# Stacked keys and first queries straight from TensorE, one 308-column scan matmul, expert tiles in three stages

### What does this kernel compute?

```python
# x (2, 512, 128), ctx (2, 154, 96); 16 heads of 8 columns; all float32
x = x + tanh(g_xattn[0]) * mlp(attention(layernorm(x), ctx))      # 128 -> 256 (relu) -> 128
x = x + tanh(g_ffn[0]) * swiglu(layernorm(x))                     # int weights / 127, hidden 384
x = x + tanh(g_xattn[1]) * (attention(layernorm(x), ctx) @ Wo + bo)   # scores clipped at 10000
logits = layernorm(x) @ Ws + bs                                   # 8 experts
w, idx = top_k(logits, 2); w = softmax(w)
y = sum over the 2 experts of w * ((silu(xt @ Wg[e]) * (xt @ Wu[e])) @ Wd[e])   # hidden 344
x = x + tanh(g_ffn[1]) * y
```

### What was edited?

The context matmul of layer 0 now produces each unit's keys three times over, in the three groups of 32 partitions, and ScalarE and VectorE write the high and low parts in place; the queries of the first unit of each layer come the same way from an extra 96-column projection. The other units' queries are still moved by DMA, now one group of four heads at a time. Loads with 97 rows are split into 96 and 1. The stacked keys lie with 154 columns a head, so that a scan is one matmul of 308 columns. Query scaling moves to ScalarE. The transposes of an expert tile's hidden rows come three tiles after its gathered rows' transpose instead of two, with a third buffer.

```diff
-EXPERTS = 21.55
+EXPERTS = 22.2
-FETCH, TURN_T, DOWN, SEND = -4.0, 0.8, 1.2, 2.2
+FETCH, TURN_T, DOWN, SEND = -4.0, 0.5, 2.75, 3.5
...
-    put(-50, ("norm", 0, 0), ("keys", 0), ("normed", 0, 0), ("turn", 0, 0), ("query", 0, 0))
+    put(-50, ("norm", 0, 0), ("keys0", 0), ("normed", 0, 0), ("stack", 0, 0), ("turn", 0, 0), ("query0", 0),
+        ("query", 0, 0))
+    put(-35, *[("keys0", j) for j in range(1, J)], every=0.3)
...
-            sp.dma_start(wk[:, :, :], a["wk"]).then_inc(ld_ctx, 16)
+            sp.dma_start(wk0[0:C, :], a["wk0"][0:C]).then_inc(ld_ctx, 16)
+            sp.dma_start(wk0[C:C + 1, :], a["wk0"][C:C + 1]).then_inc(ld_ctx, 16)
...
-                    for r, src in enumerate((qk_hi, qk_lo, qk_hi)):
-                        sp.dma_start(q_st[l][32 * r:32 * r + 32, b, :, :].bitcast(F32), src[:, b, :])\
-                            .then_inc(q_in[l * B + b], 16)
+                    for j in range(J):
+                        for r, src in enumerate((qk_hi, qk_lo, qk_hi)):
+                            if b or j:
+                                sp.dma_start(q_st[l][32 * r:32 * r + 32, b, j, :].bitcast(F32),
+                                             src[32 * j:32 * j + 32, b, :]).then_inc(q_in[l * B + b][j], 16)
...
+                    nc.scalar.copy(k_rows[0][0:96, j, :].bitcast(F32R), g_bank(turn)[0:96, 0:KW]).then_inc(k_hi_done, 1)
...
+                    nc.vector.tensor_tensor(k_rows[0][64:96, j, :].bitcast(F32R), g_bank(turn)[64:96, 0:KW],
+                                            k_rows[0][64:96, j, :], ALU.subtract).then_inc(g_read[turn % 2], 1)
...
+                    nc.scalar.activation(q_st[l][0:96, 0, 0, :], g_bank(turn)[0:96, :], ACT.Identity,
+                                         bias=bq[0:96, l, 1:2]).then_inc(q0_hi_done, 1)
...
+                    lo = q_st[l][32:64, 0, 0, :]
+                    dve.wait_ge(q0_hi_done, l + 1)
+                    nc.vector.scalar_tensor_tensor(lo, g_bank(turn)[32:64, :], bq[32:64, l, 1:2], lo.bitcast(F32),
+                                                   ALU.add, ALU.subtract).then_inc(g_read[turn % 2], 1)
...
-                    mm(o[:, :, 0:SM], queries, k_st[l][:, j, b, 2 * SM * half:2 * SM * (half + 1)])
-                    mm(o[:, :, SM:S], queries, rest.rearrange("p (h s) -> p h s", h=2)[:, :, 0:SR])\
+                    mm(ps[:, A_BANK[n % 2], 0:2 * S], queries, k_st[l][:, j, b, 2 * S * half:2 * S * (half + 1)])\
                         .then_inc(a_full, 1)
...
-                    if k >= 2:
-                        n = k - 2
+                    if k >= BEHIND:
+                        n = k - BEHIND
                         pe.wait_ge(e_hid, n + 1)
...
-                    pe.wait_ge(t_read, n + 3)
+                    pe.wait_ge(t_read, n + BEHIND + 1)
```

More of the change, by code:

```diff
@@ L43 @@
 KB = 160
+KW_ST = G * S + G * 32
 HID = 2 * D
@@ L49 @@
 MT = SLOTS // 128 + E - 1
+COLS = MT + MT % 2
 W_UP, W_DOWN = EF, 2 * EF
@@ L52 @@
 WE = 2 * EF + 3 * D
-CONSTS = (("steps", 4), ("upto", E * E), ("tile", MT), ("edge", 17), ("lane", 128), ("row", QT * TOP), ("counters", 256))
+CONSTS = (("steps", T // 128), ("upto", E * E), ("tile", MT), ("edge", COLS + 1), ("lane", 128), ("row", QT * TOP), ("counters", 256))
 RING = 4
@@ L144, in schedule @@
         put(8 * j + SET_UP["stack"], ("stack", 0, j))
-    put(SET_UP["stack1"], *[("stack", 1, j) for j in range(J)], every=5)
+    put(SET_UP["stack1"], *[("stack", 1, j) for j in range(J)], ("zero", 1), every=5)
     for u, (l, b, j) in enumerate(units()):
@@ L171, in schedule @@
         put(at + SEND * TILE, ("send", n))
-    for k in range(B * MT + 2):
+    for k in range(B * MT + 3):
         put(8 * EXPERTS + (k - 2 + TURN_T) * TILE, ("turn_t", k))
     for b in range(B):
-        put(8 * EXPERTS + ((b + 1) * MT + 3.2) * TILE, ("finish", b))
+        put(8 * EXPERTS + ((b + 1) * MT + 4.5) * TILE, ("finish", b))
     return out
@@ L284, in flamingo @@
         took = sb("took", [128, QT + 1, E], F32R)
-        over = sb("over", [128, E, 4])
+        over = sb("over", [128, E, T // 128])
         n_tiles = sb("n_tiles", [128, E])
@@ L308, in flamingo @@
         set_up = [q_st[1][:, l, :, :].rearrange("p j t -> p (j t)").bitcast(F32) for l in range(2)]
-        k_hi = [set_up[l][:, 0:KW] for l in range(2)]
-        k_lo = [set_up[l][:, KW:2 * KW] for l in range(2)]
+        k_hi, k_lo = set_up[1][:, 0:KW], set_up[1][:, KW:2 * KW]
         k_rows = [set_up[l][:, 2 * KW:2 * KW + J * KW].rearrange("p (j c) -> p j c", j=J) for l in range(2)]
         ld_ctx, ld_v, ld_q, ld_ident, ld_mask = (sem(f"ld_{n}") for n in ("ctx", "v", "q", "ident", "mask"))
-        ld_rest = sem("ld_rest")
+        ld_rest, ld_k1 = sem("ld_rest"), sem("ld_k1")
         ld_x = [sem(f"ld_x{b}") for b in range(B)]
@@ L324, in flamingo @@
         rows_one = [sem(f"rows_one{l}") for l in range(2)]
-        k_hi_done = sem("k_hi_done")
-        k_in = [sem(f"k_in{l}") for l in range(2)]
+        k_hi_done, k1_hi_done = sem("k_hi_done"), sem("k1_hi_done")
+        k_in = sem("k_in")
         k_ready = [sem(f"k_ready{l}") for l in range(2)]
@@ L339, in flamingo @@
         q_hi_done = sem("q_hi_done")
-        q_in = [sem(f"q_in{n}") for n in range(2 * B)]
+        q_in = [[sem(f"q_in{n}_{j}") for j in range(J)] for n in range(2 * B)]
+        q0_hi_done = sem("q0_hi_done")
         max_split = sem("max_split")
@@ L382, in flamingo @@
         up_ps, y_ps, t_ps = ps[:, E_BANK[0], 0:EF], ps[:, E_BANK[1], 0:D], ps[:, PV_BANK, :]
-        MOE = B * MT
+        MOE, BEHIND = B * MT, 3
         def turned_cols(k):
-            return slice(0 if k >= 2 else 384, 512 if k < MOE else 384)
+            return slice(0 if k >= BEHIND else 384, 512 if k < MOE else 384)
         consts = {}
@@ L399, in stack_keys @@
         def stack_keys(engine, l, j):
-            for first, to, width in ((0, 0, SM), (SM, G * SM, 32)):
+            for first, to, width in ((0, 0, S), (SM, G * S, 32)):
                 keys = k_rows[l][:, j, :].rearrange("p (b c) -> p b c", b=B)[:, :, first:first + width]
@@ L417, in _ @@
             sp.dma_start(ctx_t[0:C, :, 0:S], a["ctx_t"]).then_inc(ld_ctx, 16)
-            sp.dma_start(wk[:, :, :], a["wk"]).then_inc(ld_ctx, 16)
+            sp.dma_start(wk0[0:C, :], a["wk0"][0:C]).then_inc(ld_ctx, 16)
+            sp.dma_start(wk0[C:C + 1, :], a["wk0"][C:C + 1]).then_inc(ld_ctx, 16)
             sp.dma_start(x[:, QT:2 * QT, :], a["x"][1]).then_inc(ld_x[1], 16)
+            sp.dma_start(wk[0:C, :], a["wk"][0:C]).then_inc(ld_k1, 16)
+            sp.dma_start(wk[C:C + 1, :], a["wk"][C:C + 1]).then_inc(ld_k1, 16)
             for step in STEPS:
-                if step[0] == "keys":
-                    l = step[1]
+                if step[0] == "keys1":
+                    l = 1
                     wait_g_read(sp, g_turn[step])
-                    for r, src in enumerate((k_hi[l], k_hi[l], k_lo[l])):
-                        sp.dma_start(k_rows[l][32 * r:32 * r + 32, :, :], src).then_inc(k_in[l], 16)
+                    for r, src in enumerate((k_hi, k_hi, k_lo)):
+                        sp.dma_start(k_rows[l][32 * r:32 * r + 32, :, :], src).then_inc(k_in, 16)
                 if step[0] == "query":
@@ L498, in _ @@
                 if step[0] == "stack" and step[1] == 1:
-                    j = step[2]
+                    _, l, j = step
                     if j == 0:
-                        pool.wait_ge(k_in[1], 16 * 3)
                         pool.wait_ge(ld_mask, 16)
[L503 to L508, removed]
+                        pool.wait_ge(k_in, 16 * 3)
+                    stack_keys(nc.gpsimd, l, j).then_inc(k_ready[l], 1)
+                if step == ("zero", 1):
+                    pool.wait_ge(biased, B)
+                    pool.wait_ge(k_ready[0], J)
+                    pool.wait_ge(k_ready[1], J)
+                    nc.gpsimd.memset(q_st[1][96:128, :, :, :].bitcast(U32), 0).then_inc(zeroed, 1)
+                    pool.wait_ge(zeroed, 3)
                 if step == ("turn", 3, 0):
@@ L565, in _ @@
                     if l:
-                        act.wait_ge(q_in[b], 16 * 3)
-                    act.wait_ge(q_scaled, 1)
+                        for j in range(0 if b else 1, J):
+                            act.wait_ge(q_in[b][j], 16 * 3)
                     nc.scalar.activation(qk_hi[:, b, :].bitcast(F32R), g_bank(turn), ACT.Identity,
-                                         bias=bq[:, l:l + 1]).then_inc(q_hi_done, 1)
+                                         bias=bq[:, l, 0:1]).then_inc(q_hi_done, 1)
+                elif kind == "query0":
+                    l = step[1]
+                    turn = g_turn[step]
+                    wait_g_full(act, turn)
+                    if l:
+                        act.wait_ge(zeroed, 3)
+                    nc.scalar.activation(q_st[l][0:96, 0, 0, :], g_bank(turn)[0:96, :], ACT.Identity,
```

(89 more changed lines are left out.)

101 lines of the change are left out of this document (57 added, 44 removed).

### Where does the old version spend its time?

The page is one execution under the profiler, slowest core; times in us unless marked ns, Lnnn a source line. Parts: engine busy times, 40 slices in busy tenths (PEclk is TensorE's granted clock), DMA queues, the critical chain, the costliest instruction groups (busy, mean ns, idle before and its releaser), DMA issues.

```text
span 333.8 us, 4125 instructions
## 1 busy us (share of the span) xinstructions
PE 245.5 (74%) x1282; PEld 167.6 (50%) x1282; DVE 172.6 (52%) x541; ACT 116.0 (35%) x210; POOL 98.4 (29%) x102
## 2 busy tenths in 40 slices
PE   0516988999898729989788946898619888876940
PEld 0204755656544426755456623576418666654730
DVE  4175797772844246698688982135461212521212
ACT  1110254556453302455445532334412323332310
POOL 8020019700101110030000205364704556755330
PEclk9999999999999967999999987599956979999895
DMA  3360880029000150004100200011100003100003
GB/s 109 74 95 1 109 202 2 0 99 409 22 3 0 33 61 2 0 0 79 19 0 2 63 1 25 12 33 52 48 0 10 27 16 91 60 16 17 15 1 94
DMA packets 13160, 15.87 MB, mean 48 GB/s; under 512 B 3204, under 2 KB 9360, under 8 KB 13140
## 3 DMA queue, kind: packets, MB, share of 16 engines
q1 hardware_dynamic: 10402, 13.20, 16.6%
q0 software_dynamic: 1920, 2.12, 2.3%
q10 hardware_dynamic: 818, 0.30, 0.3%
HBM read 9.76 MB, written 3.54 MB: 40 GB/s over the span
## 4 chain that ended last, share of the span: by engine, by line
PE 52%; DVE 22%; DMA 8%; issue 6%; another core or an unknown queue 5%; ACT 5%; SPq 1%; POOL 0%; DVEq 0%; POOLq 0%; ACTq 0%
PE ps L910 41%; DVE mx L752 6%; DMA q_st<-qk_hi 4%; PE ps L1124 4%; DMA wk<-in_wk 2%; PE ps L976 2%; DVE ex L772 2%; PE ps L1019 2%; ACT ex L581 2%; PE ps L1134 1%; DVE k_st L403 1%; DVE x L901 1%; DMA q_st<-y_rows 1%; PE ps L942 1%
## 5 line engine op out<-in xcount | busy, mean ns | idle before, releaser
L910 PE MATMUL ps<-w_moe,f_w 128*128 x300 | 68.3, 373 | 8.9 <-issue 5.0
L752 DVE TENSOR_REDUCE mx<-ps 128x2 f32<-128x308 f32 x128 | 57.5, 473 | 32.6 <-PE ps L910 31.6
L910 PEld LDWEIGHTS ps<-k_st,q_st 128*128 128x128 f32 x256 | 45.7, 211 | 34.7 <-DVE mx L752 15.8
L910 PE MATMUL ps<-k_st,q_st 128*128 128x256 f32 (+1 forms) x256 | 52.0, 304 | 12.9 <-DMA q_st<-qk_hi 8.8
L910 PEld LDWEIGHTS ps<-w_moe,f_w 128*128 128x128 f32 x300 | 48.2, 205 | 24.8 <-issue 16.0
L581 ACT ACTIVATE ex<-ps 128x512 f32<-128x512 f32 x80 | 44.9, 597 | 21.0 <-PE ps L910 19.0
L893 DVE TENSOR_TENSOR hid<-hid,ps 128x344 f32<-128x344 f32 x30 | 15.4, 512 | 56.7 <-PE ps L910 38.0
L910 PE MATMUL ps<-q_st,k_st 128*128 128x512 f32 x80 | 40.6, 519 | 3.8 <-ACT ex L581 2.6
L534 POOL DMA_INDIRECT y_rows<-v_rest,row_of x30 | 30.3, 1008 | 40.7 <-DVE v_rest L886 25.9
L637 ACT COPY f_w<-ps 128x512 f32<-128x512 f32 (+2 forms) x32 | 17.9, 559 | 68.3 <-PE ps L1134 44.1
L526 POOL DMA_INDIRECT sg<-x_rows,row_of x30 | 31.2, 1039 | 28.6 <-DVE row_of L879 15.0
(11 more groups left out here) (121 smaller groups left out, 292.6 us busy)
## 6 DMA issues: line engine op xcount, KB each, us to landing
w_moe<-in_experts SPq DMA_DIRECT2D x8, 536.0 KB, 6.7
q_st<-qk_hi SPq DMA_DIRECT2D x8, 256.0 KB, 5.3
q_st<-qk_lo SPq DMA_DIRECT2D x4, 256.0 KB, 5.7
x_rows<-xn SPq DMA_DIRECT2D x4, 256.0 KB, 2.6
q_st<-y_rows SPq DMA_DIRECT2D x2, 512.0 KB
q_st<-q_st SPq DMA_DIRECT2D x6, 160.0 KB, 5.0
w_moe<-in_f_int SPq DMA_DIRECT2D x1, 576.0 KB, 6.8
x<-in_x SPq DMA_DIRECT2D x2, 256.0 KB, 5.7
```

What stands on the lines that cost most here:

```text
L752: nc.vector.tensor_reduce(mx[:, u % 2, k // 2, 2 * (k % 2):2 * (k % 2) + 2], ps[:, A_BANK[n % 2], 0:2 * S].rearrange("p (h s) -> p h s", h=2),
L910: return nc.tensor.matmul(o, lhsT, rhs, start=start, stop=stop, skip_group_check=True)
```

### How long did it take before?

| what | value |
|---|---|
| median time | 334.26 us |
| profiled execution: time, span | 335.59 us, 333.8 us |
| busy: TensorE, VectorE, ScalarE, GpSimd | 74%, 52%, 35%, 29% |
| mean granted TensorE clock | 0.92 |
| TensorE busy in the slice 117 to 125 us, granted clock there | 2 tenths, 6 tenths |
| first reduction of a scan (VectorE) | at 27.05 us, 0.48 us |
| VectorE's set-up steps: moments of batch 1, normalising it, low part of the queries | 0.86 + 0.38, 1.11, 0.75 us |
| VectorE: constants of the values, copy of the context, low part of the keys | 0.54 + 0.68, 0.36, 0.49 us |

### What did the forecast say?

TensorE was taken to bound most of the attention layers, waiting twice for data copied onto other partitions. Set-up 7, layer 1 9, scans 5 and experts 2 sum to 23 us saved, so 311 us, range 297 to 324.

### Did it help?

Run time went down by 5.6%.

The changed kernel takes 317.46 us in the median of ten runs, the kernel before 336.48 us on the same chip: a ratio of 0.9435, 95% interval 0.9389 to 0.948, or 19.0 us less. The forecast was 311 us with 297 to 324. The profiled execution took 315.29 us, its span is 313.5 us. Runs of one kernel fall into a faster and a slower group up to 2% apart; ratios with an interval compare the faster runs.

What follows compares the result with a forecast made beforehand.

Steps and rivals of the forecast that it cites:

- step on the experts: Expert tiles: a third stage takes at most 0.19 us idle TensorE, 0.1 us over 30 tiles: 3 us, drain returns 1.
- Set-up: Before the first reduction: split weight load near 5 us, first scan near 13, reduction near 20 instead of 27.05: 7 us saved.
- Layer 1: Start of layer 1: query DMA of 6.78 us and its issues go, 8 us, plus 1 to 2 for clock; 9 summed.
- Scans: 128 attention scans: dropping the 52-column matmul saves 0.07 us each, 9 us of TensorE, half reaching the end: 5 us.

### Why the total was right and its terms were not

**The main cause.** The 19.0 us have two parts: 12 us from the stages made earlier or cheaper ahead of the experts, and 7 us from a new place of the expert tiles in the order. With the whole expert part put back the kernel took 325.68 us, 0.9642 of the time before (0.9573 to 0.9712): 12 us stay; the trace of that run reaches the first routing 7.9 us earlier than the kernel before, that of the changed kernel 8.5 us. The other 7 us, the largest single piece, come from where the expert tiles stand in the fixed instruction order relative to the rest of batch 1's layer 1. One number, `EXPERTS` from 21.55 to 22.2 in the old kernel, with nothing else changed, took the time to 0.9743 of it (interval 0.9668 to 0.9819), 8.7 us; in the changed kernel with two stages the same number is worth 6.7 us (325.68 against 318.95). Seven tile products instead of nine were then made before batch 1's routing was done, the time between the two routings fell from 50.7 to 39.2 us in the old kernel, and tiles are not lost, only later. TensorE's busy time stayed at 94 us, its idle time fell from 26.9 to 18.3 us. Two waits show it: the last attention unit no longer stood behind the 3.17 us in which the code has TensorE load expert offsets and behind the first tile, and TensorE's wait for a tile's product, which VectorE had to make after 5 us of batch 1's routing, fell from 7.16 to 1.64 us.

That the place gains is shown; how, only in part. In the old kernel VectorE had itself stood for 4.71 us before that part of the routing, for counts whose matmuls the trace ends 5 us earlier. Such waits without a releaser fill 8.7 us of the chain between the routings in the old kernel and 2.3 us with the one number changed. Whether the place gains by the order of the work alone or by leaving fewer of these waits there was not separated.

**The forecast's step on the experts was the wrong one.** It priced the change there as a third stage alone: at most the 0.19 us of idle TensorE that one tile showed, 3 us in all, less 1 for the drain. The new place in the order was in the diff and was not priced. The pricing of the stage was wrong in kind too. The stage saves more on TensorE than its idle column shows: undisturbed tiles fall from 2.54 to 2.27 us. In the kernel before, a tile's transposes start 0.09 us after the matmuls ahead of them end by the trace, which models these ends; in the changed kernel, where they wait for an older product, they start 0.16 us before that end, an overlap which the column does not count. But the time shows none of it: with two stages at the new place the kernel took 318.95 us, the same ratio (0.9425 against 0.9435; the intervals leave room for about 3 us). GpSimd is the likely obstacle: a gather and a scatter per tile, 1.03 and 1.01 us with 0.3 us before each, are 2.65 us a tile, more than TensorE needs with either number of stages. With the scatter left out and a plain store by SyncE the time fell by another 12.6 us, and undisturbed tiles did run at 2.27 us. That run also has none of the waits without a releaser, which fill 23.1 us of the changed kernel's chain, so it shows the price of the scatter on GpSimd and not which of the two makes it; two stages without the scatter were not run. The last scatter shows 0.98 us on GpSimd, while the chain follows its data for 2.09 us from the same start. The Trainium skill, page "Perfetto Trace Analysis", section "DMA Instruction — SWDGE (GPSIMD)", says that the profiler ends such a DMA when GpSimd has generated its descriptors, not when the data has moved; the trace agrees.

**Set-up: right in kind, 7 us forecast, about 5 measured.** The forecast had the key weights landing near 5 us, the first scan near 13, and then about 6 us of VectorE's own set-up work as the new limit before a first reduction near 20 (the steps it took from its table add up to 5.2 us). The load ended at 5.74 us, and VectorE went from its set-up work into the first reduction without a pause, at 21.55 us, 5.5 us earlier than before. The first scan's matmul ran only at 20.10 us, behind transposes that wait for VectorE's normalising of batch 1. Low parts of four key groups in place of one copy, and wider stacks (1.77 us for the two multiplications of one group, 1.55 before), fill VectorE. By the first MLP 4.7 us were left. How much of this the split load gives and how much the stacks made by TensorE was not tried. The load of 97 KB in 97 rows took 7.89 us on the chain before, that of 144 KB in 96 rows, with the last row apart, 3.17 us. The Trainium skill, page "DMA: Bandwidth & Descriptors", section "Why a DMA increments its semaphore by 16 and not by 1", says that a DMA runs on the largest number of engines, up to 16, that divides the slowest dimension of both its sides; by that rule it would be one engine for 97 rows and 16 for 96. The two times fit it; the number of engines was not read from the trace.

**Layer 1: 9 us forecast, 3 gained, and not by the mechanism named.** The forecast took the whole 6.78 us DMA of the queries, with its issues and the low clock of that stretch, as time on the path, since the first scan started at its end, at 122.42 us. But behind that DMA stood a second chain, batch 1's MLP, normalisation and FFN, which had run beside it and now sets the pace: from its `o_t` copy to its FFN result the kernel before took 31.38 us, the changed one 28.28. And with layer 1's first queries moved by DMA again, but in groups of four heads, it took 27.03 us, and the kernel 318.31 us (312.03 to 318.37), no slower. So the gain does not need the queries made in place; what remains of the change there is the cut of three DMAs of 256 KB into twelve of 64 KB, of which the first scan waits for three, and that cut by itself was not run. Making the queries in place has a price: the extra projection stands in front of that MLP, whose result comes 8.69 us after the `o_t` copy, against 6.95 before and 6.94 with the DMA back.

**Scans: 5 us forecast, none shown.** The forecast let half of the TensorE time saved on the 52-column matmuls reach the end. Going back to matmuls of 256 and 52 columns gave a ratio of 0.9475 (0.9377 to 0.9572), not separable from the changed kernel's. In a dense stretch of 61 us TensorE saved 2 us of busy time and layer 0's attention ended within 0.2 us of the same moment. Two things in the traces stand against the saving. VectorE's reductions free the scan's next buffer, and the scans' waits for them are 6.3 us with two matmuls and 9.3 with one. And TensorE's granted clock from 23.5 to 39.2 us was 0.59 with one matmul (8.48 us of weight loads) and 1.00 with two (10.47 us); the way from the first reduction to batch 0's `o_t` copy, over which single traces of one kind spread by 3 us, was 48.2 us with one and 46.2 with two. How the loss divides between the two was not tried.

So the total was near by luck. Set-up, layer 1 and the scans were forecast at 21 us and brought about 9 by the traces, 12 by the run with the expert part put back; an unpriced place in the order brought 7 to 9 where 2 stood for another reason. Single traces of one kernel differ by a few us, and some 2 to 3 of the 19 us are not assigned to a stage.

### What carries over to other kernels?

In a schedule of fixed order, price every constant that moves instructions, even by two tiles: look for long chains on one engine (here 5 us of routing) and count which instructions of the other engines stand behind them. Before a stage is made faster, list for one tile the time of every engine that serves it, also one that only issues DMAs. A DMA on the chain is worth what lies between its end and the end of the next-longest chain, not its length. And compare the granted clock of a stretch before counting a saving of TensorE's time there: here the cheaper scans came with the lower one (0.59 beside 1.00).

### What did the hardware show that was not expected?

GpSimd needs 1.01 us in the mean to issue a scatter of 128 rows and 1.04 us for a gather, with 0.3 us between two. Late in its unbroken runs of them, results of TensorE reach other engines late. In the changed kernel a tile's last transpose on TensorE, and the ScalarE copy that waits for it:

```profile
237.41 0.27 PE L1176 MATMUL ps<-ident,sg 128*128 128x128 f32 x1
...
239.96 0.59 ACT L665 COPY f_w<-ps 128x512 f32<-128x512 f32 x1 [2.80 <-remote]
```

In undisturbed tiles the copy starts 0.3 us after that transpose starts; here it starts 2.55 us after, and the trace names no releaser. On the chain that ended last such pieces take 16.6 us in the kernel before, 5.2 there with `EXPERTS` alone changed, 23.1 in the changed kernel, and none without the scatter. That GpSimd's DMAs cause them is suggested by this and not shown, and whether TensorE's signals or its matmuls are held up there is open.

With one scan matmul of 308 columns in place of two, the granted clock from 23.5 to 39.2 us was 0.53 to 0.86 in five traces, with two matmuls 1.00 in three. TensorE was busy there for 13.07 of 15.7 us in the changed kernel and for 13.78 with its scans as two matmuls.

A float32r matmul of 52 columns takes 197 ns in the mean beside 407 ns for one of 256, yet dropping it, with its weight load, moved nothing beyond the intervals.
